# Attention inside a fused block: float32 probabilities in one pass, scores of four heads together, and a new order of the groups

### Which function is being tuned?

```python
def reference(x, ctx, g_xattn, g_ffn, Wq, Wk, Wv, Wo, Wr, W1, b1, W2, b2):
    # x (2, 512, 128), ctx (2, 154, 128); 16 heads of 8
    x = x + tanh(g_xattn[0]) * xattn(layernorm(x), ctx, ctx, Wq, Wk, Wv, Wo)
    x = x + tanh(g_ffn[0]) * moe(layernorm(x), Wr, W1, b1, W2, b2)
    return x

def xattn(query, key, value, Wq, Wk, Wv, Wo):
    Q, K, V = heads(query @ Wq.T), heads(key @ Wk.T), heads(value @ Wv.T)
    scores = einsum('bhqd,bhkd->bhqk', Q, K) / sqrt(8)
    scores = where(tril(ones((512, 154))), scores, -inf)
    attn = softmax(scores, axis=-1)
    return merge(einsum('bhqk,bhkd->bhqd', attn, V)) @ Wo.T

def moe(x, Wr, W1, b1, W2, b2):     # 8 experts, top 2, capacity 160 per expert and choice
    probs = softmax(x @ Wr); topv, topi = top_k(probs, 2); topv /= sum(topv)
    keep = cumsum(one_hot(topi), axis=0) <= 160
    h = gelu(x @ W1[e] + b1[e]); y = h @ W2[e] + b2[e]
    return sum over kept choices of topv * y
```

### Which lines change?

- The probabilities stay float32: one exp for each pair of heads, no float16 parts, no subtractions. Values are float32 in one part, and are placed by ScalarE right from PSUM. The values matmul of a head is one float32 matmul.
- The four score matmuls of a group are issued together and then its four masks.
- The maxima are written once, as float32r, where the packing matmul reads them; there is no split of them.
- The fold becomes four plain transposes.
- Packing for the next group stands ahead of the values, and the maxima stand in six places of a group instead of four; group 0 has eight in place of four, the last one has one in place of five.
- For the first batch the posts 2 and 4 are issued one group earlier, and post 3 ahead of the packing.
- GpSimd splits the first experts' weights in one go.

```diff
-        shares = (7, 4, 6, 6, 6, 5, 5, 5)
+        shares = (7, 8, 6, 6, 6, 5, 5, 1)
...
-        BESIDE = [(6, 0, 1), (7, 0, 2)]
-        BEHIND = [(5, 0, 0), (7, 0, 3), (8, 0, 4)]
+        BESIDE = [(6, 0, 1), (7, 0, 3)]
+        BEHIND = [(5, 0, 0), (6, 0, 2), (7, 0, 4)]
...
-                    act.activation(p0[:, t, heads, :], sc[:, heads, :], ACT.Exp, scale=SCALE)
-                    act.activation(p0_part[:, t, 0, heads, :], sc[:, heads, :], ACT.Exp,
+                    act.activation(p0[:, t, heads, :], sc[:, heads, :], ACT.Exp,
                                    scale=SCALE).then_inc(sc_free, 1)
+                act.wait_ge(sc_full, 3 * g + 3)
+                act.activation(p1[:, t, :], sc1[:, 0:Q1], ACT.Exp, scale=SCALE).then_inc(sc_free, 1)
                 if g + 1 < NG:
                     pack(g + 1)
...
-            def scores(g, pair):
+            def scores(g):
...
-                for j in (2 * pair, 2 * pair + 1):
+                for j in range(4):
                     q = slice(32 * j, 32 * j + 32)
                     pe.matmul(sc[:, j, :], k_pack[q, i, b, 0:P], q_pack[q, i, b, :], start=True, stop=False,
                               skip_group_check=True)
+                for j in range(4):
                     mm = pe.matmul(sc[:, j, 0:P], identb[:, :], mask_k0[:, :], start=False, stop=True,
                                    skip_group_check=True)
...
-                for part in range(2):
-                    if part == 0:
-                        pe.wait_ge(sc_free, 3 * g + 3)
-                    else:
-                        pe.wait_ge(p_low, 2 * g + 2)
-                    for j in range(4):
-                        pe.matmul(av[32 * j:32 * j + VW, :], v0[:, b, 4 * j + i, :],
-                                  p0_part[:, g % 2, part, j, :], start=(part == 0), stop=False,
-                                  skip_group_check=True)
-                pe.wait_ge(p1_low, g + 1)
-                for part in range(2):
-                    mm = pe.matmul(av[:, P:S], v1[:, b, i].rearrange("p j d -> p (j d)"),
-                                   p1_part[:, g % 2, part, :], start=False, stop=(part == 1),
-                                   skip_group_check=True)
-                mm.then_inc(pv_done, 1)
+                pe.wait_ge(sc_free, 3 * g + 3)
+                for j in range(4):
+                    pe.matmul(av[32 * j:32 * j + VW, :], v0[:, b, 4 * j + i, :], p0[:, g % 2, j, :],
+                              start=True, stop=False, skip_group_check=True)
+
+            def last_values(g):
+
+                b, i = divmod(g, 4)
+                pe.matmul(av[:, P:S], v1[:, b, i].rearrange("p j d -> p (j d)"), p1[:, g % 2, :],
+                          start=False, stop=True, skip_group_check=True).then_inc(pv_done, 1)
...
-                    mm = pe.matmul(ps[:, t * w:t * w + w], oT[:, g % 2, t * P:t * P + P],
-                                   fold[:, :, :].rearrange("p j d -> p (j d)"), start=(t == 0), stop=True,
-                                   skip_group_check=True)
+                    mm = pe.transpose(ps[:, t * P:t * P + P], oT[:, g % 2, t * P:t * P + P], identf[:, :])
...
                 maxima(maxima_beside(g, 0))
                 if g < NG:
-                    scores(g, 0)
+                    scores(g)
                 maxima(maxima_beside(g, 1))
-                if g < NG:
-                    scores(g, 1)
-                maxima(maxima_beside(g, 2))
                 if g < NG:
                     last_scores(g)
                 if g >= 2:
                     fold_parts(g - 2)
-                maxima(maxima_beside(g, 3))
+                maxima(maxima_beside(g, 2))
                 for when, k, n in BESIDE:
                     if when == g:
                         post(k, n)
+                if g + 1 < NG:
+                    pack(g + 1)
+                maxima(maxima_beside(g, 3))
                 if g == 1:
-                    pe.wait_ge(v_ready, 5 * B)
+                    pe.wait_ge(v_ready, 5)
                 if 1 <= g <= NG:
                     values(g - 1)
-                if g + 1 < NG:
-                    pack(g + 1)
+                maxima(maxima_beside(g, 4))
+                if 1 <= g <= NG:
+                    last_values(g - 1)
+                maxima(maxima_beside(g, 5))
...
-            def split_maxima(g):
-
-                b, i = divmod(g, 4)
-                dve.wait_ge(turn_free, uses[0])
-                heads = slice(4 * i, 4 * i + 4)
-                step(dve.tensor_copy(top2[:, :, heads, 3 * HD], top[:, b, :, heads]))
-                dve.tensor_tensor(top2[:, :, heads, 3 * HD + 1], top[:, b, :, heads],
-                                  top2[:, :, heads, 3 * HD], ALU.subtract).then_inc(top_ready, 1)
-
-            def low_parts(g):
```

More of the change, by code:

```diff
@@ L57 @@
 FAR = 8192.0
-OW = HD + 1
 NG = 4 * B
@@ L101, in build @@
         identb = sb("identb", [P, P], BF16)
+        identr = sb("identr", [P, P], F32R)
         head_mask = sb("head_mask", [P, 4, 4])
@@ L140, in build @@
         k1 = shared[:, B * H * C:B * H * C + B * 4 * P].rearrange("p (b i j k) -> p b i j k", b=B, i=4, j=4)
[L141 to L145, removed]
+        v0 = sb("v0", [P, B, H, VW])
+        v1 = sb("v1", [P, B, 4, 4, VW])
+        top = sb("top", [P, QT, H, 4 * HD], F32R)
         p0_all = sb("p0_all", [P, 2 * 4 * S])
@@ L223, in build @@
         var_ready, rstd_ready, xn_ready = sem("var_ready"), sem("rstd_ready"), sem("xn_ready")
-        kv_ps, kT_ready, v_copied, v_ready = (sem(n) for n in ("kv_ps", "kT_ready", "v_copied", "v_ready"))
+        kv_ps, kT_ready, v_ready = (sem(n) for n in ("kv_ps", "kT_ready", "v_ready"))
         minus_ready, k_packed_ps, k_packed = sem("minus_ready"), sem("k_packed_ps"), sem("k_packed")
@@ L230, in build @@
         turn_full, turn_free = sem("turn_full"), sem("turn_free")
-        top_ready, pack_raw_ready, pack_ready = sem("top_ready"), sem("pack_raw_ready"), sem("pack_ready")
+        pack_raw_ready, pack_ready = sem("pack_raw_ready"), sem("pack_ready")
         sc_full, sc_free, pv_done = sem("sc_full"), sem("sc_free"), sem("pv_done")
-        p_low, p1_low = sem("p_low"), sem("p1_low")
         oT_ready = sem("oT_ready")
         w_high, w_split, w_late_split = sem("w_high"), sem("w_split"), sem("w_late_split")
-        fold_made = sem("fold_made")
-        cleared, v_part, v_left = sem("cleared"), sem("v_part"), sem("v_left")
+        upto_cleared = sem("upto_cleared")
+        cleared = sem("cleared")
         gate_ready = sem("gate_ready")
@@ L277, in maxima_beside @@
             todo = maxima_todo[sum(shares[:g + 1]):sum(shares[:g + 2])]
-            cut = (0, 1, 2, 3, None)
+            cut = (0, 1, 2, 3, 4, 5, None) if g else (0, 1, 2, 4, 5, 6, None)
             return todo[cut[n]:cut[n + 1]]
@@ L283, in build @@
         for g in range(NG + 2):
-            turns += ["maximum" for n in range(3) for _ in maxima_beside(g, n)]
+            turns += ["maximum" for n in (0, 1) for _ in maxima_beside(g, n)]
             turns += [("fold", g - 2)] if g >= 2 else []
-            turns += ["maximum" for _ in maxima_beside(g, 3)]
+            turns += ["maximum" for _ in maxima_beside(g, 2)]
             turns += ["after" for when, _, _ in BESIDE if when == g]
             turns += [("pack", g + 1)] if g + 1 < NG else []
+            turns += ["maximum" for n in (3, 4, 5) for _ in maxima_beside(g, n)]
             turns += ["after" for when, _, _ in BEHIND if when == g]
@@ L321, in _ @@
                 if e == SPLIT_FIRST:
-                    sp.wait_ge(p_low, 2 * NG)
+                    sp.wait_ge(pv_done, NG)
                 sp.dma_start(w1_whole(e), w1[e]).then_inc(w_in[e], 16)
@@ L388, in _ @@
                                base=0, pattern=[[0, 4], [-1, P]], channel_multiplier=1)
+            pool.tensor_copy(identr[:, :], identf[:, :])
             pool.tensor_copy(identb[:, :], identf[:, :]).then_inc(consts2, 1)
@@ L401, in _ @@
             pool.wait_ge(cleared, 2)
-            step(pool.memset(v0[:, :, :, PARTS * HD:PARTS * HD + 1], 1.0))
+            step(pool.memset(v0[:, :, :, HD:HD + 1], 1.0))
             for j in range(4):
-                step(pool.memset(v1[32 * j:32 * j + C1, :, :, j, PARTS * HD:PARTS * HD + 1], 1.0))
+                step(pool.memset(v1[32 * j:32 * j + C1, :, :, j, HD:HD + 1], 1.0))
             step(pool.memset(block_mask[:, :], 1.0))
@@ L440, in _ @@
                                    ALU.mult).then_inc(k_ready, 1)
[L441 to L447, removed]
+            pool.memset(upto[:, :], 1.0).then_inc(upto_cleared, 1)
             keys_for_max(1, 0)
-            pool.wait_ge(fold_made, 1)
+            pool.wait_ge(upto_cleared, 1)
             pool.affine_select(out=upto[:, :], in_=upto[:, :], compare_op=ALU.is_ge, fill=0.0,
@@ L472, in split_weights @@
                     last.then_inc(w_split, 1)
[L474 to L487, removed]
+            for n in range(2 * SPLIT_FIRST):
```

(104 more changed lines are left out.)

20 lines of the change are left out of this document (1 added, 19 removed).

### Where does the old version spend its time?

One profiled execution on the slowest core, in us unless ns is written; L12 is line 12 of the kernel. 1 busy time (PEld: TensorE's weight loads), 2 busy tenths in 40 slices (PEclk: granted clock), 3 DMA queues, 4 the chain that ended last, 5 costly groups with the idle time before them and its releaser, 6 DMA issues.

```text
span 204.5 us, 2277 instructions
## 1 busy us (share of the span) xinstructions
PE 145.1 (71%) x686; PEld 98.0 (48%) x690; DVE 126.0 (62%) x306; ACT 87.2 (43%) x150; POOL 92.8 (45%) x131
## 2 busy tenths in 40 slices
PE   0597775998999999999899754300499999982000
PEld 0264332444464545557367542300299999981000
DVE  5977669785838472654929466790067788691034
ACT  2265463737553727082381360300167555731022
POOL 6867686319420805010501278485000667677600
PEclk9999955588855855585555555555569999999555
DMA  4997000003300000000001941011650000101164
GB/s 126 271 245 223 2 0 0 2 3 102 103 0 0 2 0 3 0 0 0 3 0 46 275 143 40 30 53 37 133 131 0 15 28 28 31 26 45 34 182 128
DMA packets 19196, 12.74 MB, mean 62 GB/s; under 512 B 2440, under 2 KB 17623, under 8 KB 19184
## 3 DMA queue, kind: packets, MB, share of 16 engines
q1 hardware_dynamic: 17616, 10.37, 19.5%
q0 software_dynamic: 1280, 2.10, 3.3%
q10 hardware_dynamic: 288, 0.13, 0.2%
HBM read 7.57 MB, written 5.32 MB: 63 GB/s over the span
## 4 chain that ended last, share of the span: by engine, by line
PE 44%; issue 28%; DVE 11%; POOL 5%; SPq 5%; ACT 4%; DMA 3%; POOLq 0%; DVEq 0%
PE sc L748 8%; PE turn L714 6%; PE turn L792 6%; PE av L775 4%; POOL slots L497 3%; PE av L780 3%; PE sc L750 3%; PE turn L729 2%; SPq L328 2%; DMA xn_all<-results 2%; ACT q_pack_all L564 2%; DVE top L1020 2%; SPq L329 2%; DVE top L1029 2%; PE turn L735 2%
## 5 line engine op out<-in xcount | busy, mean ns | idle before, releaser
L1020 DVE TENSOR_REDUCE top<-turn 128x3 f32<-128x462 f32 (+2 forms) x44 | 26.0, 602 | 22.4 <-PE turn L714 13.1
L507 POOL DMA_INDIRECT results<-p,result_of x24 | 25.0, 1043 | 27.4 <-DVE p L1223 18.7
L714 PE MATMUL turn<-shared,q_all 128*128 128x462 f32 (+2 forms) x44 | 25.8, 601 | 2.9 <-DVE top L1020 1.1
L483 POOL TENSOR_TENSOR p_part<-p,p_part 128x384 f16<-128x384 f32 x8 | 7.3, 913 | 40.7 <-ACT p_part L601 40.7
L497 POOL DMA_INDIRECT slots<-rows,slot_of x16 | 16.9, 1058 | 14.8 <-DVE slot_of L1114 10.6
L748 PE MATMUL sc<-q_pack_all,w_all 32*128 32x512 f32 x32 | 20.6, 643 | 2.4 <-ACT q_pack_all L564 2.3
L564 ACT ACTIVATE q_pack_all<-turn 128x512 fp32r<-128x512 f32 x8 | 4.8, 597 | 33.7 <-PE turn L735 33.7
L594 ACT ACTIVATE p_all<-sc 128x1024 f32<-128x1024 f32 x16 | 16.4, 1027 | 6.2 <-PE sc L750 5.5
L1041 DVE TENSOR_TENSOR parts_all<-p_all,parts_all 128x1024 f16<-128x1024 f32 x16 | 18.8, 1217 | 0.0
L937 PE MATMUL sc<-q_all,w_all 128*128 128x320 f32 x96 | 17.6, 337 | 0.1
L595 ACT ACTIVATE parts_all<-sc 128x1024 f16<-128x1024 f32 x16 | 16.4, 1025 | 0.0
(11 more groups left out here) (178 smaller groups left out, 299.1 us busy)
## 6 DMA issues: line engine op xcount, KB each, us to landing
W<-w SPq DMA_DIRECT2D x8, 256.0 KB, 3.3
p_all<-w SPq DMA_DIRECT2D x8, 256.0 KB, 2.9
slots<-slot SPq DMA_DIRECT2D x1, 1320.0 KB, 9.9
parts_all<-slots SPq DMA_DIRECT2D x8, 132.0 KB, 2.4
results<-zeros SPq DMA_DIRECT2D x1, 1024.0 KB, 11.2
xn_all<-results SPq DMA_DIRECT2D x4, 256.0 KB, 3.7
X<-x SPq DMA_DIRECT2D x2, 256.0 KB, 3.5
out<-X SPq DMA_DIRECT2D x4, 128.0 KB, 1.9
```

Source lines behind the costliest of these rows:

```text
L507: nc.gpsimd.indirect_dma_start(out=results, out_offset=bass.IndirectOffsetOnAxis(ap=result_of[0:m, e, n:n + 1], axis=0), in_=y[0:m, e % 2, ...
L714: mm = pe.matmul(o, qT[:, 0, b, qt * P:qt * P + P], kTr[:, b, h0:h0 + nh, 0:keys], start=True, stop=(qt >= 2), skip_group_check=True)
L1020: dve.tensor_reduce(top[:, b, qt, h0:h0 + nh], ps[:, 0:nh * keys].rearrange("p (h k) -> p h k", h=nh), AX.X, ALU.max).then_inc(turn_free, 1)
```

### How fast was the old version?

| | |
|---|---|
| time, median of 3 runs | 206.73 us (206.38 to 210.78) |
| span of the profiled execution | 204.5 us |
| TensorE matmul busy | 145.1 us (71%) |
| VectorE busy | 126.0 us (62%) |
| ScalarE busy | 87.2 us (43%) |
| GpSimd busy | 92.8 us (45%) |
| mean granted TensorE clock | 0.696 |
| attention groups | about 23 to 114 us |
| first expert row block wanted | about 142 us |

### What did the forecast say?

It took the matrix engine at half clock as the bound: groups minus 8 to plus 12 us, hidden waits minus 4, start minus 5, posts about 1 spared, making 189 to 209 us. Predicted 197 us, range 181 to 211.

### What happened to the run time?

Run time went down by 15.5%.

The changed kernel takes 173.91 us (median, 173.41 to 179.94) against 207.66 us for the kernel before: a ratio of 0.845, 95% interval 0.836 to 0.853. The forecast was 197 us with a range of 181 to 211.

What follows compares the result with a forecast made beforehand.

Steps and rivals of the forecast that it cites:

- the sum at half clock: Whole kernel with the matrix engine staying at half clock: all terms together make 189 to 209 us.
- denser matmul work: In the attention, it may bring back the full clock, as from 42.7 us (0.84); kernel near 182 us, three in ten.
- the forecast's own terms for a group: Scores, fold and values of four heads at half clock: minus 1 to plus 1.5 us, over eight groups minus 8 to plus 12.
- hidden waits: In each group, packing ahead of the values hides some 0.5 us of wait: minus 4 us.
- earlier posts: Posts issued earlier spare about 1 us.
- a shorter start: At the start, the vector engine's cast of the maxima and its placing of the values fall away: minus 5 us, an estimate.
- The full-clock case: Attention groups end at vector work of some 6 us and the kernel near 182 us; three in ten.
- The scores: Per group, 3.8 us of score matmuls and masks become about 0.9 for four strips and 0.9 for masks: minus 1.9.
- The values: Per group, some 1.8 us of float16 strips and last keys become 3.5 to 5.9 us in float32: plus 1.8 to 4.2.
- The lower of the two sums: Values of a group if all four float32 strips overlap: 3.5 us, plus 1.8.
- The fold: Per group, eight passes of 1.74 us become four transposes at 0.90 us: minus 0.85.
- the 3.22 us cast: The vector engine's cast of the maxima, placed at the start; it falls away, within the start's minus 5 us.

### Why the prediction missed

**The main cause.** The time fell from 207.7 to 173.9 us because the attention took 54.1 us in place of 91.0, and it did so since TensorE kept the full clock (mean granted clock 1.00 of 2.4 GHz, before 0.60) and needed less time at it. Two parts of the change make that. The kernel before with only these two, the four score matmuls issued together and the float32 probabilities and values, took 174.5 us; with the first alone it took 190.6, with the second alone 195.0. Putting the alternation of scores and masks back into the changed kernel gave 202.0 us.

**The clock was the missed step.** The forecast took half clock as the base and gave the full clock three chances in ten, with 182 us for it. That weight was the error, and the sum at half clock (189 to 209 us) was therefore not the case that came. Its reason for the full clock, denser matmul work, did not hold either: the stretch that it took as example (42.7 to 52.5 us before, clock 0.84) had TensorE busy for 87% of the time, less than the 98% of a stretch at half clock, and the kernel before with only the two parts named above held the full clock at 85%. What the traces show ahead of the falls are two things. One is alternating scores: in the kernel before four of the five falls in the attention came among them or within 1.5 us behind, as here, where the last score matmul of a group takes 0.78 us in place of 0.50:

```profile
55.56 0.50 PE L748 MATMUL sc<-q_pack_all,w_all 32*128 32x512 f32 x1
56.15 0.78 PE L748 MATMUL sc<-q_pack_all,w_all 32*128 32x512 f32 x1
```

The other is a longer wait for VectorE or ScalarE. The change took away the alternation and work of both engines. Load put back on these two engines alone, with TensorE's work unchanged, cost 13 us (187.0 us), by waits at the full clock (7.4 us a group in place of 6.6) and by two falls in the attention behind waits of 1.42 and 2.91 us.

That the direction was right is in part luck: at half clock the forecast's own terms for a group came to minus 8 to plus 12 us in all, and its gain rested on hidden waits, earlier posts and a shorter start, which became longer.

**The full-clock case was too slow as well.** The forecast let a group end there at some 6 us of VectorE work. That was VectorE's load before, with the low parts that the change removes: in the changed kernel VectorE was busy 3.8 to 4.7 us in a group of 6.4 to 6.8, and TensorE 6.2 to 6.6. The measured time is 8 us below the 182 forecast for this case, so a higher chance for it would not have given the right number by itself.

**The scores were undersized.** The forecast had minus 1.9 us a group at half clock from strips that run side by side, down to 1.8 us. The mechanism is right: four strips take 0.50 us together and 1.19 us in sequence on one strip. At half clock four strips and four masks took 1.34 us in place of 3.8 (38.56 to 39.90 us in the kernel with the load put back), minus 2.4. What it did not see is that the 3.8 us held a wait at each switch, and that the clock hangs on this stretch. Alternating quarter-row and full-row matmuls cost 0.59 us a pair at the full clock, and with full rows for both 0.36; scores and masks shrank from 2.4 to 0.83 us at the full clock, and a whole group from 8.4 us with alternation to 6.4 to 6.8 us. The Trainium skill, page TensorEngine Tiling (Array Packing), section Key Properties, says that a change of the tiling mode drains TensorE; the two paces agree with it. The Trainium skill, page TensorE: Matmul & The Clock Gate, section Part 3: Packing small matmuls, gives 3.07 times for four strips of 32 rows and 512 columns; this case's 1.19 against 0.50 us is 2.4 times, and for these float32r matmuls the measurement decides.

**The values were oversized on one side.** The forecast left open whether the two passes of each float32 strip queue, five deep, 5.9 us with the last keys at half clock. They don't: eight instructions over four column strips took 1.07 us at the full clock and 1.89 us at half, about the same as one such matmul by itself (1.02 and 1.91 us). The lower of the two sums, plus 1.8 us, was the right one. Nor do more columns hold the clock: with values and probabilities in float16, low parts left out, these matmuls took 0.40 us and the kernel 166.5 us, with the clock at 1.00 until 65 us, near the attention's end.

**The fold was sized nearly right.** The forecast had 0.90 us for four transposes at half clock; in the changed kernel they take 0.63 us at the full clock, and in the kernel with alternating scores, while its clock was down, 1.10 us.

**The start went the other way.** Forecast: minus 5 us there, as the 3.22 us cast falls away. That cast stood behind the first score, not ahead of it: TensorE waited 3.25 us for it at 29.5 us, and from the first group's scores to the second's passed 10.5 us before and 6.9 us after, so this term came inside the attention. The start itself became longer: the first score comes at 30.51 us, 6.8 us later than before. The buffers grew to float32 and their clearing on VectorE doubled, so that the layer norm of the second batch met a GpSimd instruction that it used to miss. The timelines of the two kernels, before and after:

```profile
11.78 0.91 DVE L1136 MEMSET top<- 128x1024 uint32 x1 [0.15 <-issue]
12.77 1.11 DVE L1013 TENSOR_SCALAR xn_all<-X,mean_var,rstd 128x128 f32<-128x128 f32 x4
14.74 2.76 POOL L414 TENSOR_TENSOR shared<-kT_part,head_mask 128x1540 fp32r<-128x1540 f32 x1
```

```profile
12.76 1.76 DVE L1078 MEMSET top<- 128x2048 f32 x1 [0.37 <-issue]
14.45 3.64 DVE L975 TENSOR_SCALAR xn_all<-X,mean_var,rstd 128x128 f32<-128x128 f32 x4
15.04 2.76 POOL L407 TENSOR_TENSOR shared<-kT_part,head_mask 128x1540 fp32r<-128x1540 f32 x1
18.14 1.12 PE L653 MATMUL sc<-identf,xn_all 128*128 128x128 f32 x4 [2.64 <-DVE xn_all L975]
25.91 1.91 PE L647 MATMUL sc<-xn_all,WQ 128*128 128x512 f32 x2
```

The layer norm took 3.64 in place of 1.11 us, beside GpSimd's 2.76; with the longer clearing it ended 4.2 us later. The other 2.6 us are TensorE's: it stood still for 2.64 us before the rows of this layer norm, and behind that its matmuls took up to twice their time until about 30 us (the last line above, 1.91 us against 1.02 before). That is the lower clock, though the page's row reads 1.00 there: in the run with all scores on one strip the same matmul took 1.91 us and the row reads 0.50. With float16 values, whose clearing is half as long (0.48 us for 0.91, twice), the layer norm took 0.93 us, ended just as that GpSimd instruction began, and the first score came at 23.14 us. In the kernel with the two parts alone, which clears the smaller buffer of maxima, the first score came at 23.70 us. The Trainium skill, page SBUF — State Buffer, section SBUF: two separate sides, describes a pair of ports that VectorE, in its faster modes or with two inputs in SBUF, and GpSimd hold one at a time; the traces agree, here and at the 3.22 us cast beside GpSimd's 4.30 us in the kernel before.

**Packing ahead and the new order.** The forecast had 4 us from hidden waits and 1 from earlier posts. Groups did become shorter: 7.4 us each with the two parts and the old order (35.16 to 57.36 us holds three), mostly 6.3 to 6.8 us with the new, and the attention 54.1 in place of 56.5. But the kernel with the old order took 174.5 us, no longer than the changed one: what the order gives in the attention (2.4 us) and behind it (5.1 us), the late start of 6.8 us takes back. Against the kernel before 2.3 us were spared behind the attention.

**What stays open**: which property of the alternating stretch brings the clock down. With full rows (scores of four heads summed, another computation) no alternating stretch brought the clock down, but the waits between the matmuls were gone too. With quarter rows in sequence and no such waits it held through four groups and fell only at waits of 3.08 and 1.87 us for a layer norm; yet it was down until 51 us, and the time scattered from 177.6 to 196.2 us. A test with the waits alone was not made. Alternation does not bring the clock down each time: the changed kernel with it put back ran the scores of two groups, at 51.7 and 60.0 us, and kept the full clock. Nor does a wait bring it down each time: the changed kernel waited 1.88 us at 74 us and kept the full clock.

### What carries over to other kernels?

Where TensorE looks fully busy at the lower clock, don't cost a change at that clock alone: look at what TensorE did ahead of each fall, work out what limits a round at the full clock with the work that the change leaves, and if the change takes away both the alternation and the waits for other engines, give the full clock the greater weight. Issue matmuls that use few rows next to each other, on different strips, rather than in turns with full-row ones. After a change of type or size of a buffer at the start, look which VectorE instructions now stand beside a long GpSimd instruction.

### What did the runs show of the hardware?

- The busy row did not tell of the clock's fall: a group with alternating matmuls showed TensorE busy 8.18 of 8.38 us, and the clock fell in the next one, while a kernel with TensorE busy 48.00 of 56.52 us kept the full clock.
- The granted-clock row can miss a stretch at the start: it read 1.00 for the changed kernel up to 30 us, where a matmul took 1.91 us that takes 1.02 at the full clock.
- The clock fell behind waits of TensorE of 1.42, 2.91 and 3.12 us, yet not behind one of 1.88 us in the changed kernel.
- A quarter-row matmul of 512 columns alternating with a full-row one of 128: 0.59 us a pair at the full clock; both with full rows, 0.36 us.
- Float32 matmuls overlap over four column strips though each is two instructions: 1.07 us for eight of 512 columns, against 1.02 us for two alone.
- A fallen clock can stay down long under busy work: from 17 to about 50 us, with TensorE busy 33.2 of 36 us, in the run with all scores on one strip.
- An execution can stand at a granted clock of 0.75 for most of its length: from 32 to 95 us and through the experts in one with full rows, where eight value matmuls took 1.27 to 1.32 us in place of 1.07.
- VectorE's two-input subtraction of 0.23 us took 4.25 us beside a GpSimd instruction of 4.30 us.
